# The second layer's film, shifts and bounds between the last output sums of a step, and its weight loads in the middle of one

## Chip, cores and metric

The kernel runs on one core of a Trainium2 chip. The metric is the time of one execution on the device, in microseconds (us), as the median of several runs; a hardware profile of one more execution shows where the time goes.

## What is computed

Two layers of linear attention with a conditioned output stage ("film") are applied to x, 16 sequences of 512 rows of 512. Cut to one layer:

```python
xn = layernorm(x) * g + b
q, k, v = xn @ Wq + bq, xn @ Wk + bk, xn @ Wv + bv    # k masked to -inf, v to 0
q = softmax(q, within a head)                         # 16 heads in layer 0, 8 in layer 1
k = softmax(k, over the rows)
y = q @ (k.T @ v)                                     # per head
scale, shift = split(silu(cond) @ W_emb + b_emb)      # one row of 1024 per sequence
h = layernorm(y) * (1 + scale) + shift
x = x + silu(h) @ W_out + b_out
```

The second layer takes the first one's x and has weights of its own.

## The kernel before

All products are made of float16 halves: each float32 operand is scaled by a power of two and split into a high and a low half, and three products (high x high, high x low, low x high) are summed in PSUM. The scale of a weight needs the largest absolute value of its columns ("bound"), brought across the partitions by a small product with TensorE (`column_max`, PSUM bank `SPARE`) and then a few one-column operations on VectorE (`largest`, `power` and the store of `gs`: `weight_scale`). After that ScalarE writes the high half and the scaled weight (`split_weight`, eight instructions), and GpSimd the low half (`weight_lo`, four).

The work is a chain of 33 steps. A unit is one sequence of one layer: units 0 to 15 are the first layer, 16 to 31 the second. Step u makes keys, queries and values of unit u (A in the code), and attention, y, film and output of unit u-1 (Bu, v = u-1), and it normalizes the input of unit u+1 (N). Every engine has its own instruction stream, written out in this order by hand, and steps 18 to 29 are a loop; the engines meet by semaphores. TensorE's order within a step: keys 0, attention, keys 1, ys 0, keys 2, ys 1, keys 3, ys 2, queries 0, ys 3, then values and queries in turn, then the four output products. Keys, queries and values go through three PSUM banks in turn, so a product waits until VectorE or ScalarE have read the bank of three products before.

VectorE's order (`step`, line 1124 on): statistics of the next x, key_max 0, As lo (the low half of the attention matrix, which the ys need; its high half, As hi, is ScalarE's), key_max 1, then per tile the statistics of y, film_a, film_b, query and value work, silu; at the end `written(0)` to `written(3)`, each an output evacuation `output(t)` that waits for an output product. In steps whose next unit belongs to the first layer, `written(2)` also holds `all_masked`, which waits for the mask row that GpSimd prepares (`mask_add`) at the end of its step.

SP issues all transposes by DMA (x, h, query and Ks, the transposed keys that attention reads), then the film row of the sequence (gb) and four stores of the result, one behind the other, each after a wait. ScalarE issues the loads of the second layer's weights, 1 MB each. The second layer's bias row of the output (bo) is loaded by SP at the end of step 15, and GpSimd's four residual sums at the start of step 16 wait for it. At a step's start GpSimd makes these sums, then x_std, y_std(0) (whose yr_std film_b(0) on VectorE takes), the low halves and query norms.

The second layer's preparation is spread over steps 2 to 16 by dictionaries called `extras`: for a step's number, what to add at a named place (`also(name)`). On VectorE "start" is ahead of the first statistics, "key1" behind key_max(1), and "late" ahead of written(0). On ScalarE "key1" is behind key_exp(1), "end" behind the last q_hi. On TensorE "query0" is behind ys(3). film_read adds the bias to the film products; film_rows_first and film_rows_second make the film rows and their bound, film_scale scales them; weight_shift centres a weight; weight_bound takes its bound.

Of the kernel before, what the change touches and what calls it, by code (L numbers as in the profile page):

```python
# [31 lines left out]
FILM, VAL = 4, 5  # L32
# [5 lines left out]
def build(nc, x, cond, mask0, mask1, w, vec, out):  # L38

    with ExitStack() as ctx:  # L40
# [546 lines left out]
        def _(act):  # L587
# [45 lines left out]
            def step(u, side, A, Bu, N, extra={}):  # L633
# [12 lines left out]
                def tanh(t):  # L646
                    act.wait_ge(dve_fb, 4 * v + t + 1)
                    if t >= 2 or reused(u, 2):
                        act.wait_ge(dve_h, 4 * v + t - 1)
                    elif t == 0:  # L650
                        act.wait_ge(s_fst, 16)
                    nc.scalar.activation(th[:, t % 2, :], yh[:, t, :], ACT.Tanh, scale=c1(Bu[0], INV + FILM)).then_inc(act_th, 1)

                def h_hi(t):
                    act.wait_ge(dve_h, 4 * v + t + 1)
                    if t >= 2:
                        act.wait_ge(s_ht[t - 2], 16 * v + 16)
                    elif reused(u, 2):
                        act.wait_ge(s_ht[t + 2], 16 * v)
                    nc.scalar.activation(hhl[:, t % 2, HI, :], yh[:, t, :], ACT.Copy).then_inc(act_hhi, 1)  # L660
# [100 lines left out]
                if A:  # L761
# [3 lines left out]
                    q_hi(0)  # L765
                h_hi(1)
                tanh(3)
                if A:
# [41 lines left out]
            def second_weight(m):  # L810
                act.wait_ge(pe_film, 8)
                load_weight(1, m)
# [5 lines left out]
            def plain_step(u, extra={}):  # L818
                step(u, u % 2, unit(u) if u < 2 * B else None, unit(u - 1) if u else None, unit(u + 1) if u < 2 * B - 1 else None, extra)

            extras = {2: {"end": lambda: film_early(0)}, 3: {"key1": lambda: film_early(1), "end": lambda: film_early(2)},
                      4: {"end": film_late},
                      6: {"key1": lambda: second_weight(WK), "end": lambda: second_weight(WQ)}, 7: {"key1": lambda: second_weight(WV)},
                      12: {"end": lambda: split_weight(1, WK)}, 14: {"key1": lambda: split_weight(1, WQ)},
                      15: {"key1": lambda: split_weight(1, WV), "end": last_weight}, 16: {"end": lambda: split_weight(1, WO)}}
            for u in range(18):
# [9 lines left out]
        def _(dve):  # L836
# [178 lines left out]
            def step(u, side, A, Bu, N, extra={}):  # L1015
# [214 lines left out]
                if A:  # L1230
                    query_factor(3)
                    k_lo(3)
                    v_lo(3)
                written(1)
                written(2)
                written(3)

# [50 lines left out]

            def second_film():
                film_read(1, 1)  # L1290
                film(1)

# [20 lines left out]
            def plain_step(u, extra={}):  # L1313
                step(u, u % 2, unit(u) if u < 2 * B else None, unit(u - 1) if u else None, unit(u + 1) if u < 2 * B - 1 else None, extra)

            extras = {5: {"start": lambda: film_read(1, 0)}, 6: {"start": second_film, "key1": lambda: film_scale(1)},
                      8: {"start": second_norm}, 9: {"start": lambda: weight_shift(1, WK)}, 10: {"start": lambda: weight_shift(1, WQ)},
                      11: {"start": lambda: weight_shift(1, WV)}, 12: {"start": lambda: weight_bound(1, WK), "key1": scale_key},
                      13: {"start": lambda: weight_bound(1, WQ), "key1": scale_query},
                      14: {"start": lambda: weight_bound(1, WV), "key1": scale_value},  # L1320
                      16: {"key1": lambda: weight_bound(1, WO), "late": scale_output}}
            for u in range(18):
# [9 lines left out]
        def _(pe):  # L1332
# [48 lines left out]
            def step(u, side, A, Bu, N, extra={}):  # L1381
# [141 lines left out]
                for t in range(NT):  # L1523
                    output(t)

            pe.wait_ge(pool_const, 4)
# [16 lines left out]
            def plain_step(u, extra={}):  # L1543
# [4 lines left out]
                      12: {"key1": lambda: column_max(1, WK)}, 13: {"key1": lambda: column_max(1, WQ)},  # L1548
                      14: {"key1": lambda: column_max(1, WV)}, 16: {"query0": lambda: column_max(1, WO)}}
            for u in range(18):  # L1550
# [40 lines left out]
```

## Time and profile before

| | us |
|---|---|
| median of 3 runs | 1649.08 (1647.66 to 1653.73) |
| the profiled execution | 1642.93 |
| its span, first to last instruction | 1640.7 |
| TensorE busy | 1575.6 (96%) |
| VectorE busy | 1350.1 (82%) |
| GpSimd busy | 1050.1 (64%) |
| ScalarE busy | 819.1 (50%) |
| mean granted TensorE clock | 0.991 of full speed |

PE is TensorE, DVE VectorE, ACT ScalarE, POOL GpSimd; SPq and ACTq are DMA issues by SP and ScalarE. Idle time of an engine that others do not wait for costs nothing; what counts is the time in which the engine that sets the pace waits, and what ended the wait. A time written with a plus, such as +8.6, counts from the first attention product of the step.

### The profile page before, as it was taken

What the parts mean: (1) busy time and instruction counts of PE and PEld (TensorE: products, weight loads), DVE (VectorE), ACT (ScalarE), POOL (GpSimd) and SP (SyncE); (2) the same over time, 40 slices, a digit from 0 to 9 for tenths busy, and PEclk for the clock granted to TensorE, in tenths of its full rate; (3) what the DMA queues carried; (4) which work ended last, traced back from release to release, by engine and by line L of the source; (5) the groups of instructions that cost most, each with busy time, mean ns of one, the idle gap of its engine ahead of it and who ended that gap; (6) DMA issues with size and microseconds to landing.
All of it is one profiled execution on the core that took longest, in us unless ns stands there. A gap on an engine that the chain in (4) does not pass through costs nothing.

```text
span 1640.7 us, 29082 instructions
## 1 busy us (share of the span) xinstructions
PE 1575.6 (96%) x9442; PEld 801.3 (49%) x9442; DVE 1350.1 (82%) x2588; ACT 819.1 (50%) x1460; POOL 1050.1 (64%) x1089
## 2 busy tenths in 40 slices
PE   7889999999999999999998999999999999999995
PEld 3345444544455545454544555555545555555453
DVE  6888787688887978998888988888888888888884
ACT  3654355434554435665546554444555555445541
POOL 3466666565765666767767866676676666666752
PEclk9989999999999999999999999999999999999998
DMA  9447785677856767666676667766766667667534
GB/s 282 98 111 156 179 190 117 159 168 169 173 128 137 160 125 172 125 140 146 154 163 139 146 148 154 160 156 145 166 138 145 147 152 159 156 143 168 115 86 114
DMA packets 598656, 245.67 MB, mean 150 GB/s; under 512 B 544822, under 2 KB 553030, under 8 KB 598556
## 3 DMA queue, kind: packets, MB, share of 16 engines
q1 hardware_dynamic: 591756, 234.98, 64.5%
q10 hardware_dynamic: 6800, 9.44, 1.9%
q8 instruction: 53, 0.87, 0.2%
q14 instruction: 47, 0.39, 0.1%
HBM read 76.44 MB, written 33.69 MB: 67 GB/s over the span
## 4 chain that ended last, share of the span: by engine, by line
PE 74%; DVE 9%; POOL 4%; issue 4%; SPq 4%; DMA 3%; ACT 2%; DVEq 0%; POOLq 0%; ACTq 0%
PE ps L1405 63%; PE ps L1450 5%; PE ps L1467 4%; SPq L287 1%; DVE yh L1049 1%; PE ps L1377 1%; SPq L277 1%; POOL qf L425 1%; DVE ybs L1030 1%; POOL qhl L425 1%; DVE kf L1025 1%; DVE Vs L1105 1%; PE ps L1354 1%; DMA x_mid<-xr 1%; DVE yh L1101 1%
## 5 line engine op out<-in xcount | busy, mean ns | idle before, releaser
L1405 PE MATMUL ps<-wsp,xT 128*128 128x512 f16 x3072 | 680.5, 381 | 18.7 <-DVE Vs L1105 15.5
L1405 PEld LDWEIGHTS ps<-wsp,xT 128*128 128x128 f16 x3072 | 297.2, 98 | 377.0 <-DVE Vs L1105 25.3
L1405 PE MATMUL ps<-xT,wsp 128*128 128x512 f16 x1536 | 352.3, 379 | 1.6 <-DMA xT<-khl 1.3
L1405 PE MATMUL ps<-wsp,hT 128*128 128x512 f16 x1536 | 338.1, 380 | 12.8 <-DMA hT<-hhl 12.8
L425 POOL TENSOR_TENSOR xr<-xin,bo 128x512 f32<-128x512 f32 x128 | 159.2, 1274 | 179.4 <-DMA x_mid<-xr 84.1
L639 ACT ACTIVATE kf<-kf,nkmax 128x512 f32<-128x512 f32 x128 | 92.0, 718 | 345.1 <-DVE nkmax L1025 345.1
L1405 PEld LDWEIGHTS ps<-wsp,hT 128*128 128x128 f16 x1536 | 150.6, 98 | 195.0 <-DMA hT<-hhl 13.4
L1405 PEld LDWEIGHTS ps<-xT,wsp 128*128 128x128 f16 x1536 | 146.2, 98 | 161.3 <-issue 3.0
L425 POOL TENSOR_TENSOR qhl<-qf,qhl 128x512 f16<-128x512 f32 x128 | 153.4, 1198 | 99.2 <-ACT qhl L686 99.2
L425 POOL TENSOR_TENSOR qf<-qf,rq 128x512 f32<-128x512 f32 x128 | 170.6, 1333 | 72.0 <-DVE rq L1089 72.0
L425 POOL TENSOR_TENSOR xh<-xh 128x512 f16<-128x512 f32 x126 | 154.4, 1226 | 81.6 <-ACT xh L631 81.3
L425 POOL TENSOR_TENSOR hhl<-yh,hhl 128x512 f16<-128x512 f32 x128 | 169.9, 1337 | 25.8 <-ACT hhl L660 25.1
L1115 DVE SCALAR_TENSOR_TENSOR xr<-ps,sc,xr 128x512 f32<-128x512 f32 x128 | 95.3, 745 | 88.6 <-PE ps L1405 88.3
L686 ACT ACTIVATE qhl<-qf 128x512 f16<-128x512 f32 x128 | 80.6, 630 | 152.0 <-POOL qf L425 152.0
L644 ACT ACTIVATE qf<-qf,sc 128x512 f32<-128x512 f32 x128 | 91.9, 718 | 119.6 <-DVE qf L1074 119.6
L1025 DVE CUSTOM_DVE_ANT_0 kf<-ps,madd,sc 128x512 f32<-128x512 f32 x128 | 95.8, 748 | 57.1 <-PE ps L1405 42.0
L624 ACT ACTIVATE xh<-xin,xnb,xr_std 128x512 f32<-128x512 f32 x126 | 101.3, 804 | 63.0 <-POOL xnb L461 62.9
L1101 DVE SCALAR_TENSOR_TENSOR yh<-th,yh 128x512 f32<-128x512 f32 x128 | 128.7, 1027 | 0.0
L1065 DVE TENSOR_REDUCE nqmax<-ps 128x16 f32<-128x512 f32 (+1 forms) x128 | 86.9, 679 | 40.4 <-PE ps L1405 37.2
L1467 PEld LDWEIGHTS ps<-As,qT 128*128 128x128 f16 x1536 | 95.6, 98 | 38.5 <-issue 11.1
L1467 PE MATMUL ps<-As,qT 128*128 128x128 f16 x1536 | 106.2, 219 | 8.5 <-issue 8.2
L1049 DVE SCALAR_TENSOR_TENSOR yh<-yh,yr_std,gb 128x512 f32<-128x512 f32 x128 | 107.8, 843 | 7.0 <-POOL yr_std L425 6.9
(143 smaller groups left out, 2018.7 us busy)
## 6 DMA issues: line engine op xcount, KB each, us to landing
gb<-film_rows SPq DMA_DIRECT2D x32, 512.0 KB, 4.7
x_mid<-xr SPq DMA_DIRECT2D x64, 256.0 KB, 5.2
xin<-x_mid SPq DMA_DIRECT2D x16, 1024.0 KB, 5.4
out<-xr SPq DMA_DIRECT2D x64, 256.0 KB, 4.4
xin<-in_x SPq DMA_DIRECT2D x15, 1024.0 KB, 5.4
madd<-in_mask_BxS_ik SPq DMA_DIRECT2D x16, 256.0 KB, 3.5
wsp<-in_L_cond_W_emb ACTq DMA_DIRECT2D x4, 1024.0 KB, 6.1
madd<-in_mask_BxSx_fk SPq DMA_DIRECT2D x16, 256.0 KB, 3.4
```

The source lines that it names most:

```text
L425: return nc.gpsimd.tensor_tensor(o, a, b, op)
L624: nc.scalar.activation(x_full(w, t), xin[side][:, t, :], ACT.Identity, bias=xnb[:, 1, t:t + 1], scale=xr_std[:, t:t + 1]).then_inc(act_xn, 1)
L639: nc.scalar.activation(kf[:, c, :], kf[:, c, :], ACT.Exp, bias=nkmax[:, c:c + 1], scale=-1.0, accum_out=ksum[:, c:c + 1]).then_inc(act_ke, 1)
L644: nc.scalar.activation(qf[:, t % 3, :], qf[:, t % 3, :], ACT.Exp, scale=c1(A[0], CQ)).then_inc(act_qe, 1)
L1025: nc.vector.tensor_tensor_reduce(out=kf[:, c, :], in0=ps[:, bank(order, "k", c), :], in1=madd[:, :], scale=c1(A[0], CK), scalar=FAR, op0=A ...
L1049: stt(yh[:, t, :], yh[:, t, :], yr_std[:, t:t + 1], gb[:, 1, :], ALU.mult, ALU.add).then_inc(dve_fb, 1)
L1065: nc.vector.reduce_max(nqmax[:, t, 0:HEADS[A[0]]], heads(ps[:, bank(order, "q", t), :], A[0]), AX.X, negate=True).then_inc(dve_qmax, 1)
L1101: stt(yh[:, t, :], th[:, t % 2, :], 1.0, yh[:, t, :], ALU.add, ALU.mult).then_inc(dve_h, 1)
L1115: stt(xr[1 - side][:, t, :], ps[:, YBANK[t], :], c1(Bu[0], CO), xr[1 - side][:, t, :], ALU.mult, ALU.add).then_inc(dve_o, 1)
L1405: last = mm(ps[:, into, :], stationary(a, k), moving(b, k), start=(n == 0), stop=(n == 11))
L1450: last = mm(ps[:, TAIL, P * c:P * c + P], st[:, a, t, P * c:P * c + P], mv[:, b, t, P * c:P * c + P], start=(n == 0), stop=(n == 11))
L1467: last = mm(ps[:, YBANK[t], P * c:P * c + P], qT[:, a, c, P * t:P * t + P], As[:, b, c, :], start=(n == 0), stop=(n == 2))
```

## The change

ScalarE gets a place "middle", behind h_hi(1), and five loads go there from "end". VectorE gets places "written1" and "written2", behind written(1) and written(2). What stood at the "start" of step u goes to "written2" of step u-1; the second layer's film is cut in two, at "written1" and "written2" of step 5. In step 16 the bound of the output weight goes from "key1" to "written1", and its scale from "late" to "written2". TensorE's column maximum for it goes from behind ys(3) to behind the fourth output product.

```diff
@@ ScalarE, step @@
                 h_hi(1)
+                also("middle")
                 tanh(3)
@@ ScalarE, places @@
-            extras = {2: {"end": lambda: film_early(0)}, 3: {"key1": lambda: film_early(1), "end": lambda: film_early(2)},
-                      4: {"end": film_late},
-                      6: {"key1": lambda: second_weight(WK), "end": lambda: second_weight(WQ)}, 7: {"key1": lambda: second_weight(WV)},
+            extras = {2: {"middle": lambda: film_early(0)}, 3: {"key1": lambda: film_early(1), "middle": lambda: film_early(2)},
+                      4: {"middle": film_late},
+                      6: {"key1": lambda: second_weight(WK), "middle": lambda: second_weight(WQ)}, 7: {"key1": lambda: second_weight(WV)},
                       12: {"end": lambda: split_weight(1, WK)}, 14: {"key1": lambda: split_weight(1, WQ)},
-                      15: {"key1": lambda: split_weight(1, WV), "end": last_weight}, 16: {"end": lambda: split_weight(1, WO)}}
+                      15: {"key1": lambda: split_weight(1, WV), "middle": last_weight}, 16: {"end": lambda: split_weight(1, WO)}}
@@ VectorE, step @@
                 written(1)
+                also("written1")
                 written(2)
+                also("written2")
                 written(3)
@@ VectorE, film in two parts @@
-            def second_film():
+            def film_first():
                 film_read(1, 1)
-                film(1)
+                film_rows_first(1)
+
+            def film_second():
+                film_rows_second(1)
+                spread_max(1, FILM)
@@ VectorE, places @@
-            extras = {5: {"start": lambda: film_read(1, 0)}, 6: {"start": second_film, "key1": lambda: film_scale(1)},
-                      8: {"start": second_norm}, 9: {"start": lambda: weight_shift(1, WK)}, 10: {"start": lambda: weight_shift(1, WQ)},
-                      11: {"start": lambda: weight_shift(1, WV)}, 12: {"start": lambda: weight_bound(1, WK), "key1": scale_key},
-                      13: {"start": lambda: weight_bound(1, WQ), "key1": scale_query},
-                      14: {"start": lambda: weight_bound(1, WV), "key1": scale_value},
-                      16: {"key1": lambda: weight_bound(1, WO), "late": scale_output}}
+            extras = {4: {"written2": lambda: film_read(1, 0)}, 5: {"written1": film_first, "written2": film_second},
+                      6: {"key1": lambda: film_scale(1)}, 7: {"written2": second_norm},
+                      8: {"written2": lambda: weight_shift(1, WK)}, 9: {"written2": lambda: weight_shift(1, WQ)},
+                      10: {"written2": lambda: weight_shift(1, WV)}, 11: {"written2": lambda: weight_bound(1, WK)},
+                      12: {"key1": scale_key, "written2": lambda: weight_bound(1, WQ)},
+                      13: {"key1": scale_query, "written2": lambda: weight_bound(1, WV)},
+                      14: {"key1": scale_value}, 16: {"written1": lambda: weight_bound(1, WO), "written2": scale_output}}
@@ TensorE @@
                 for t in range(NT):
                     output(t)
+                    also(f"output{t}")
...
-                      14: {"key1": lambda: column_max(1, WV)}, 16: {"query0": lambda: column_max(1, WO)}}
+                      14: {"key1": lambda: column_max(1, WV)}, 16: {"output3": lambda: column_max(1, WO)}}
```

VectorE at the end of step 5 and the start of step 6, before (xr<-ps is an output evacuation, nan<-madd is all_masked, wsp here are the film rows, xbs<-xin the statistics of x):

```order
L1115 SCALAR_TENSOR_TENSOR xr<-ps,sc,xr 128x512 x2
L1011 TENSOR_REDUCE nan<-madd 128x1
L1013 TENSOR_SCALAR nan<-nan 128x1
L1115 SCALAR_TENSOR_TENSOR xr<-ps,sc,xr 128x512
L948 TENSOR_TENSOR wsp<-ps,wsp 16x512
L952 MEMSET sc 128x1
L954 TENSOR_TENSOR wsp<-wsp 16x512
L955 TENSOR_TENSOR wsp<-wsp 16x512
```

The same place after, where the first four film rows stand ahead of output 2, and the rest, which opens with the row of line 966, ahead of output 3:

```order
L1116 SCALAR_TENSOR_TENSOR xr<-ps,sc,xr 128x512
L949 TENSOR_TENSOR wsp<-ps,wsp 16x512
L953 MEMSET sc 128x1
L955 TENSOR_TENSOR wsp<-wsp 16x512
L956 TENSOR_TENSOR wsp<-wsp 16x512
L957 TENSOR_TENSOR wsp<-wsp 16x512
L1116 SCALAR_TENSOR_TENSOR xr<-ps,sc,xr 128x512
L1012 TENSOR_REDUCE nan<-madd 128x1
L1014 TENSOR_SCALAR nan<-nan 128x1
L966 SCALAR_TENSOR_TENSOR wsp<-wsp 16x512
```

The film's rows now stand on both sides of all_masked, and output 3 comes behind all of them.

TensorE in step 16, before (ps<-spread,part is the column maximum, ps<-wsp,xT queries and values, ps<-wsp,hT the output products, ps<-xT,wsp keys, ps<-Vs,Ks the attention of step 17):

```order
L1467 MATMUL ps<-As,qT 128x128 x12
L1364 MATMUL ps<-spread,part 128x128
L1405 MATMUL ps<-wsp,xT 128x512 x84
L1405 MATMUL ps<-wsp,hT 128x512 x48
L1405 MATMUL ps<-xT,wsp 128x512 x12
L1450 MATMUL ps<-Vs,Ks 128x128 x48
```

And after:

```order
L1475 MATMUL ps<-As,qT 128x128 x12
L1413 MATMUL ps<-wsp,xT 128x512 x84
L1413 MATMUL ps<-wsp,hT 128x512 x48
L1372 MATMUL ps<-spread,part 128x128
L1413 MATMUL ps<-xT,wsp 128x512 x12
L1458 MATMUL ps<-Vs,Ks 128x128 x48
```

The column maximum moved behind the last of the 48 output products. On VectorE the rows at the end of step 16, after, show what waits for it (kam<-wsp is the bound, sc<-ps takes the maximum, gs is the scale that ScalarE's split waits for):

```order
L1116 SCALAR_TENSOR_TENSOR xr<-ps,sc,xr 128x512
L881 TENSOR_REDUCE kam<-wsp 128x4
L851 TENSOR_REDUCE sc<-kam 128x1
L852 TENSOR_SCALAR spread<-ident,sc 128x128
L1116 SCALAR_TENSOR_TENSOR xr<-ps,sc,xr 128x512
L858 TENSOR_REDUCE sc<-ps 128x1
L863 TENSOR_SCALAR sc<-sc 128x1
L864 TENSOR_SCALAR sc<-sc 128x1
L865 TENSOR_SCALAR sc<-sc 128x1
L866 TENSOR_SCALAR sc<-sc 128x1
L909 TENSOR_SCALAR gs<-mhalf,sc 128x4
```

The bound stood in the middle of step 16 and the scale ahead of its first output evacuation; now they frame the third.

## Rows read from the trace of the kernel before

**Rows 1.** Windows from attention to attention, steps 16, 17: busy per engine, PEclk, DMA.

```profile
850.50:903.73 53.23, 49.10 (x290) 24.65 (x291) 41.61 (x81) 28.25 (x50) 32.72 (x35) 0.97 0.67 146
903.73:950.53 46.80, 46.80 (x289) 24.09 (x288) 39.88 (x73) 23.75 (x42) 35.78 (x37) 1.00 0.66 151
```

**Rows 2.** List of waits, attention's line: total us, times, longest.

```profile
PE ps L1450 <- DMA Ks<-khl: 6.0, 4, 2.1
```

**Rows 3.** Timeline, TensorE: start, duration, instruction, in brackets the wait before.

```profile
359.35 0.83 PE L1467 MATMUL ps<-As,qT 128*128 128x128 f16 x12 [3.55 <-issue]
...
507.95 0.83 PE L1467 MATMUL ps<-As,qT 128*128 128x128 f16 x12 [0.46 <-issue]
...
678.59 10.53 PE L1405 MATMUL ps<-wsp,xT 128*128 128x512 f16 x48 [1.13 <-DVE Vs L1105]
...
872.84 2.76 PE L1405 MATMUL ps<-wsp,xT 128*128 128x512 f16 x12 [1.01 <-DVE qf L1074]
878.73 12.22 PE L1405 MATMUL ps<-wsp,xT 128*128 128x512 f16 x48 [3.12 <-DVE Vs L1105]
```

**Rows 4.** Instructions of tile Ks from 388 to 405, end of step 6: landing.

```profile
DMA to landing us min/median/max: 3.3/3.5/7.8
```

**Rows 5.** Timeline, end of step 6: ScalarE and its load; SP's transposes.

```profile
378.96 0.63 ACT L660 ACTIVATE hhl<-yh 128x512 f16<-128x512 f32 x1
...
386.96 0.62 ACT L660 ACTIVATE hhl<-yh 128x512 f16<-128x512 f32 x1
...
394.12 0.39 ACTq L785 DMA_DIRECT2D wsp<-in_L_cond_Wq  x1
...
383.39 1.28 SPq L299 DMA_TRANSPOSE hT<-hhl  x1
...
397.32 4.40 SPq L287 DMA_TRANSPOSE qT<-qhl  x1
```

**Rows 6.** Timeline, VectorE, end of step 5 and start of step 6.

```profile
345.17 0.75 DVE L1115 SCALAR_TENSOR_TENSOR xr<-ps,sc,xr 128x512 f32<-128x512 f32 x1 [1.57 <-PE ps L1405]
347.15 0.69 DVE L1011 TENSOR_REDUCE nan<-madd 128x1 f32<-128x512 f32 x1 [1.23 <-POOL madd L446]
...
348.60 0.67 DVE L948 TENSOR_TENSOR wsp<-ps,wsp 16x512 f32<-16x512 f32 x1
...
351.40 0.68 DVE L965 SCALAR_TENSOR_TENSOR wsp<-wsp 16x512 f32<-16x512 f32 x1
...
354.54 1.27 DVE L988 BATCH_NORM_STATS2 xbs<-xin 128x6 f32<-128x512 f32 x2
```

**Rows 7.** Timeline, VectorE, steps 16 and 17.

```profile
866.62 0.75 DVE L1049 SCALAR_TENSOR_TENSOR yh<-yh,yr_std,gb 128x512 f32<-128x512 f32 x1 [2.20 <-POOL yr_std L425]
...
893.61 0.28 DVE L857 TENSOR_REDUCE sc<-ps 128x1 f32<-128x128 f32 x1
...
895.01 0.75 DVE L1115 SCALAR_TENSOR_TENSOR xr<-ps,sc,xr 128x512 f32<-128x512 f32 x1
...
901.35 0.75 DVE L1115 SCALAR_TENSOR_TENSOR xr<-ps,sc,xr 128x512 f32<-128x512 f32 x1 [1.84 <-PE ps L1405]
...
915.07 0.75 DVE L1049 SCALAR_TENSOR_TENSOR yh<-yh,yr_std,gb 128x512 f32<-128x512 f32 x1
```

**Rows 8.** Timeline, ScalarE, then GpSimd, steps 16 and 17.

```profile
900.40 2.55 ACT L616 ACTIVATE wsp<-wsp,gs 128x512 f32<-128x512 f32 x4
...
906.61 0.78 ACT L736 ACTIVATE As<-ps 64x256 f16<-64x256 f32 x2 [0.97 <-PE ps L1450]
...
859.05 4.95 POOL L425 TENSOR_TENSOR xr<-xin,bo 128x512 f32<-128x512 f32 x4 [8.06 <-DMA bo<-in_L_cond_b_out]
...
903.04 4.51 POOL L425 TENSOR_TENSOR wsp<-wsp 128x512 f16<-128x512 f32 x4 [1.76 <-ACT wsp L616]
907.51 4.94 POOL L425 TENSOR_TENSOR xr<-xin,bo 128x512 f32<-128x512 f32 x4
```

**Rows 9.** Timeline, SP, end of step 15.

```profile
851.95 0.94 SPq L409 DMA_DIRECT2D bo<-in_L_cond_b_out  x1
```

## The prediction

> **What bounds the kernel now.** I read first the busy time by step, between two starts of the attention products: an undisturbed step is 46.80 us long and TensorE is busy for all of it (the second line of [rows 1]). So only time in which TensorE waits can be won, and the next views are the list of waits and TensorE's timeline. The waits in steps 2 to 17 are of three kinds. Four, in all 6.0 us, stand before the attention of steps 3, 4, 7 and 16 and end with the landing of a Ks transpose [rows 2]. One of 3.55 us stands before the first ys product of step 6, and one of 0.46 us at the same place in step 9. The rest end with a VectorE evacuation in the middle of a step: 1.13 us in step 12, 1.01 and 3.12 us in step 16 [rows 3]. Step 16 is 53.23 us long: 46.80, 0.26 for its column maximum, and 6.17 of loss. Of these, 1.7 us are the clock: the 48 products behind the 3.12 us wait took 12.22 us, those behind the wait of step 12 took 10.53 [rows 3], and the mean granted clock of the step is 0.97 [rows 1], so after that wait it fell for a few us to the lower level (1.2 GHz).
>
> **The loads moved to the middle.** In step 6 the 1 MB load of Wq starts at 394.12, behind ScalarE's last instruction. The last Ks transpose then takes 7.8 us to land, where the median is 3.5 [rows 4], and the next transpose holds SP for 4.40 us, to 401.7, where others take 1.28 [rows 5]. Attention waits for the slowest Ks. With the load in the middle the last Ks transpose lands undisturbed and the 6.0 us go. What is late next: the load meets the transposes of the middle. It kept SP until 7.6 us after its issue. Its new place in step 6 is behind h_hi(1), 378.96; the second h transpose was issued 4.4 us later, at 383.39, so it may slip by 3.2 us, and h_hi(3) at 386.96, which waits for it, had 0.3 us to spare (383.39 + 3.3 = 386.7) [rows 4, 5]. Queued behind h_hi(3) on ScalarE are query_exp(3), k_hi(3), q_hi(2) and q_hi(3); for these wait the last query parts of GpSimd, then mask_add, and for that all_masked on VectorE, which already waits 1.23 us there [rows 6]. What a late start of VectorE costs, step 9 shows: 2.7 us of shifts ahead of it, 0.46 us on TensorE [rows 3]. I take 0.4 us for each of the five loads: 2.0 back. Bounds: nothing back; or 1.4 each (7.0), if the last Ks transpose slips past its slack. **Loads: -4.0 us, from -6.0 to +1.**
>
> The Trainium skill ("DMA: Bandwidth & Descriptors", section "Issuing engines are not separate DMA queues") says that DMAs of any engine run on the same 16 DMA engines and interleave. By that rule the load hurts whatever it overlaps, so a move alone could return the same 6 us elsewhere; the landing times of [rows 4] agree that it hurts, and whether anyone waits in the new place is a matter of the slack above.
>
> **The second layer's film.** Now it takes VectorE from 348.60 to 354.54, of which the first part (to 351.40) is 2.80 us and the second 3.14 [rows 6], all of it ahead of step 6's statistics and of As lo, for which the 3.55 us wait stands. After the change the first part fills the wait of 1.57 us ahead of output 2 and the 1.23 us ahead of all_masked: 2.80 of 2.80, hidden. The second part stands behind all_masked. There output 3 had no wait at all: it lies between all_masked (from 347.15, 0.8 us) and the film read at 348.60. So nothing hides the 3.14 us: they delay output 3, then step 6 as before. As lo comes 2.8 us earlier, and 3.55 - 2.8 = 0.75 us of wait is left. **Film: -2.8 us, from -3.55 to 0.**
>
> **Film read, norm vectors, shifts and bounds of steps 4 to 13.** The title puts them between the last output sums, but in first-layer steps all_masked has used up that gap [rows 6]. They only change places with output 3: VectorE comes to the statistics of the next step at the same time. Output 3 and its store are up to 3 us later; GpSimd takes the fourth residual sum some 4 us after its first, so that is a us of delay at most, in a chain with more slack. **0 us, from -1 to +1.**
>
> **Step 16, first half.** The bound leaves the middle. That alone is worth nothing: VectorE stood idle for 2.20 us behind it, waiting for yr_std from GpSimd [rows 7], because GpSimd waited 8.06 us, until 859.05, for the new bo row [rows 8]. SP issued bo at 851.95 [rows 9], behind a transpose held up by the W_out load and behind four stores. Relative to attention (850.50) bo was issued at +1.45 and landed at +8.55. With W_out loaded earlier the issue comes at +0.2 (without the delay) to +1.5 (late again by a slipped middle), the landing, for which 5 to 7.1 us stand between an ordinary store and this row, at +5.2 to +8.6; I take +6.8. Film_b(0) follows 7.57 us behind the landing (866.62). In step 17 it starts at 915.07, +11.34, and TensorE just doesn't wait [rows 1, 7]: from this point on each us costs one. (Step 16: 16.12 - 11.34 = 4.8, against 1.01 + 3.12 + 0.26 seen.) So 6.8 + 7.6 - 11.4 = 3.0 us of loss without a drop of the clock, where 6.17 were. **Step 16: -3.1 us, from -4.8 to 0.**
>
> **Step 16, end, and step 17.** The scale of W_O ran from 893.61 to 895.01 [rows 7], 1.4 us that nobody waited for, and ScalarE split W_O (2 x 2.55 us) as soon as it came to it, to 902.95 [rows 8]. Now its column maximum stands behind TensorE's fourth output product. Output 3 began at 901.35, so the maximum is there at about 901.6, the scale is out 1.3 us later, and the split runs from 903.0 to 908.1: 5.1 us late. Queued behind it on ScalarE are key_exp(0) and As hi, which started at 906.61: now at 909.0, which holds the first ys product for about 1.7 us. On GpSimd the low half of W_O (4.51 us from 903.04) and the four residuals (4.94 us from 907.51) [rows 8] follow with no idle time between, then x_std, y_std(0), and on VectorE film_b(0). The whole chain slips by 5.1 us: film_b(0) at 920.1, which is +16.1 from an attention that starts 0.26 later. By the rule of step 16 that costs 16.1 - 11.4 = 4.7 us in step 17 (the 1.7 are part of it), 6.4 if the clock falls too. **Step 17: +4.7 us, from +3.4 (some slack that I don't see) to +6.4.** The bound at written(1) ends before that maximum can run, so it costs nothing.
>
> **Sum.** -4.0 - 2.8 + 0 - 3.1 + 4.7 = -5.2 us. The profiled execution took 1642.93 us and becomes about 1637.7. It is 6 us shorter than the median of the three runs (1649.08, 1647.66 to 1653.73), so the same difference gives 1649.1 - 5.2 = 1643.9 as the time: 0.3% less, within 0.5% (8.2 us), about what a measurement of this kernel can tell from no change.
>
> **Rivals.** (a) All that is moved is really hidden: loads -6.0, film -3.55, step 16 -4.8, and step 17 +4.7: -9.7 us, 1639.4. For it: in the profile h_hi(3) of step 6 did not wait for the h transpose. Against: the 0.3 us of h_hi(3). (b) The shifts and bounds gain as the title has it: their waits (0.46 in step 9 and like ones in 10 and 11, 1.13 in step 12 and what is like it in 13 and 14, some 3 us) go on top of my sum: -8.3 us, 1640.8. Against it: the all_masked row. (c) Slower: the loads in the middle hold the second h transpose, through h_hi(3) and GpSimd also the last query and key parts, and attention waits as before. This decides from a slip of 3 us: +1 for the loads, step 16 gains nothing since bo is as late as before, film -2.8, step 17 with a drop of the clock +6.4: +4.6 us, 1653.7; where output products also wait for h, 2 us in each of two steps or more, over +8.2. (d) The W_O split is hidden: step 17 costs nothing and the sum is -9.9, 1639.2. Against it: film_b(0) waits for this very chain, and step 16 shows what such a delay does.
>
> **How the numbers follow.** Forecast (between -8.2 and +2) 0.62; (a) 0.10; (b) 0.08; (d) 0.08; (c) 0.12, of which a third is past +8.2. (a) and (d) lie past -8.2, and of (b) a half: faster 0.22, slower 0.04, within 0.5% 0.74. The range must hold (a), (b) and (d), down to 1639.2 less a little for the scatter of a median of three (1.4 us below it in the runs shown), and of (c) the larger part above: 1637 to 1653.
>
> **What would show it.** Steps 3, 4, 7 and 16 without a wait for Ks; step 6 with 0.5 to 1 us before ys; steps 9 to 14 as before; output 3 late by the extra's length; in step 16 GpSimd's first residual at +6 to +8; in step 17 the split ending near +4, film_b(0) at +16, and 4 to 5 us of TensorE waits. It is wrong if step 17 has no waits, or if there are waits of over 1 us ahead of output products in steps 2, 3, 4, 6 and 15.

## The result, and the profile after

| | us |
|---|---|
| median after, 6 runs | 1638.72 (1637.53 to 1639.50) |
| median before, 6 runs beside them | 1649.04 (1646.12 to 1653.73) |
| ratio, 95% interval | 0.9936 (0.9922 to 0.9951) |
| profiled execution after; its span | 1639.50; 1637.6 |

The change gains 10.3 us, 0.64%, and the whole interval lies below 1: twice the -5.2 us that were forecast, and outside "within 0.5%". The two profiled executions differ by only 3.4 us (1642.93 and 1639.50): the profile of before was one of its quickest executions, that of after the longest of its six. What the profile of before lacked is found below. Two executions of the experiments below, one of 4296.33 us (the output weight's part alone) and one of 5912.89 us (shifts and bounds alone), were disturbed; the ratios leave them out, the medians count them.

The list of waits of TensorE after, first four lines (total us, times, longest). The line of [rows 2] is gone: attention waits for no Ks.

```profile
PE ps L1413 <- DVE Vs L1106: 18.1, 13, 5.3
PE ps L1413 <- DMA hT<-hhl: 12.9, 1, 12.9
PE ps L1475 <- issue: 6.2, 8, 1.6
PE ps L1537 <- DMA af<-in_L_cond_norm_bias: 4.7, 1, 4.7
```

Windows from attention to attention, steps 6, 16 and 17 after, columns as in [rows 1]:

```profile
345.63:394.47 48.84, 47.36 (x291) 24.41 (x290) 44.23 (x89) 24.69 (x44) 31.92 (x33) 1.00 0.76 185
838.42:892.36 53.94, 50.23 (x292) 24.98 (x290) 42.40 (x84) 25.19 (x46) 34.65 (x36) 0.94 0.64 146
892.36:946.73 54.37, 50.18 (x289) 24.63 (x288) 40.35 (x75) 27.56 (x49) 36.00 (x37) 0.94 0.57 133
```

Step 6 was 53.03 us and is 48.84. Step 16 was 53.23 and is 53.94, step 17 was 46.80 and is 54.37. TensorE's timeline after, the waits in these steps, columns as in [rows 3]:

```profile
352.62 0.83 PE L1475 MATMUL ps<-As,qT 128*128 128x128 f16 x12 [1.33 <-issue]
...
860.07 2.76 PE L1413 MATMUL ps<-wsp,xT 128*128 128x512 f16 x12 [0.59 <-DVE qf L1075]
...
865.96 13.39 PE L1413 MATMUL ps<-wsp,xT 128*128 128x512 f16 x48 [3.13 <-DVE Vs L1106]
...
898.28 0.83 PE L1475 MATMUL ps<-As,qT 128*128 128x128 f16 x12 [0.49 <-issue]
...
914.65 2.76 PE L1413 MATMUL ps<-wsp,xT 128*128 128x512 f16 x12 [0.58 <-DVE qf L1075]
...
920.54 13.41 PE L1413 MATMUL ps<-wsp,xT 128*128 128x512 f16 x48 [3.12 <-DVE Vs L1106]
```

The 48 products that take 10.53 us undisturbed took 13.39 and 13.41: about 1 us before the end of both waits of 3.1 us the granted clock fell to 1.2 GHz, for 6.8 us, and the windows show a mean of 0.94. In [rows 3] it was 12.22, a fall of 3.4 us.

VectorE's timeline, end of step 5 and start of step 6, the counterpart of [rows 6]:

```profile
339.00 0.67 DVE L949 TENSOR_TENSOR wsp<-ps,wsp 16x512 f32<-16x512 f32 x1
339.77 1.33 DVE L955 TENSOR_TENSOR wsp<-wsp 16x512 f32<-16x512 f32 x1
341.14 0.98 DVE L956 TENSOR_TENSOR wsp<-wsp 16x512 f32<-16x512 f32 x1
342.05 0.67 DVE L957 TENSOR_TENSOR wsp<-wsp 16x512 f32<-16x512 f32 x1
342.76 0.75 DVE L1116 SCALAR_TENSOR_TENSOR xr<-ps,sc,xr 128x512 f32<-128x512 f32 x1
343.43 0.68 DVE L1012 TENSOR_REDUCE nan<-madd 128x1 f32<-128x512 f32 x1
...
347.14 0.74 DVE L1116 SCALAR_TENSOR_TENSOR xr<-ps,sc,xr 128x512 f32<-128x512 f32 x1
347.80 1.27 DVE L989 BATCH_NORM_STATS2 xbs<-xin 128x6 f32<-128x512 f32 x2
```

Both waits of [rows 6], 1.57 and 1.23 us, are filled. The second part of the film, in the rows left out, still stands ahead of output 3 and of the statistics.

ScalarE, then GpSimd, then SP, end of step 15 to step 17, the counterpart of [rows 8, 9]:

```profile
891.31 2.56 ACT L610 ACTIVATE wsp<-wsp,gs 128x512 f16<-128x512 f32 x4 [5.78 <-DVE gs L909]
893.78 2.54 ACT L616 ACTIVATE wsp<-wsp,gs 128x512 f32<-128x512 f32 x4
896.93 0.76 ACT L736 ACTIVATE As<-ps 64x256 f16<-64x256 f32 x2
...
846.27 4.95 POOL L425 TENSOR_TENSOR xr<-xin,bo 128x512 f32<-128x512 f32 x4 [4.75 <-DMA bo<-in_L_cond_b_out]
...
896.40 4.51 POOL L425 TENSOR_TENSOR wsp<-wsp 128x512 f16<-128x512 f32 x4 [7.64 <-ACT wsp L616]
900.87 4.95 POOL L425 TENSOR_TENSOR xr<-xin,bo 128x512 f32<-128x512 f32 x4
...
839.47 0.92 SPq L409 DMA_DIRECT2D bo<-in_L_cond_b_out  x1
```

ScalarE waited 5.78 us for the scale (gs), and GpSimd 7.64 us for the split. The four residuals start at +8.51 of step 17 where they started at +3.78. The bo row of step 16 was issued at +1.05 and landed at +7.85.

The loads in the middle. ScalarE's load of W_out in step 15 and h_hi(3), then SP's transposes behind the load:

```profile
817.59 0.37 ACTq L786 DMA_DIRECT2D wsp<-in_L_cond_W_out  x1
...
826.39 0.63 ACT L660 ACTIVATE hhl<-yh 128x512 f16<-128x512 f32 x1 [0.58 <-DMA hT<-hhl]
...
820.76 2.32 SPq L277 DMA_TRANSPOSE Ks<-khl  x1
823.18 1.26 SPq L299 DMA_TRANSPOSE hT<-hhl  x1
```

One transpose holds SP for 2.32 us in place of 1.28, and h_hi(3) waits 0.58 us for an h transpose, the place where the prediction saw 0.3 us of slack. TensorE has no wait behind the load, nor one for Ks: step 15 is 48.86 us, where it was 51.08.

### The profile page after: what moved, and what is told of

It is laid out like the page before. It is cut to its first block, busy times and chain, and to the rows that moved or that the text cites. A ratio compares the mean times of both kernels' runs of the same rounds, so it can differ in the third digit from the quotient of the medians.

```text
span 1637.6 us, 29084 instructions
## 1 busy us (share of the span) xinstructions
PE 1582.1 (97%) x9442; PEld 803.2 (49%) x9442; DVE 1347.9 (82%) x2588; ACT 818.5 (50%) x1460; POOL 1048.1 (64%) x1089
## 4 chain that ended last, share of the span: by engine, by line
PE 77%; DVE 8%; POOL 5%; issue 4%; DMA 2%; ACT 2%; SPq 1%; DVEq 0%; POOLq 0%; ACTq 0%
PE ps L1413 67%; PE ps L1458 5%; PE ps L1475 4%; DVE yh L1050 1%; DMA xT<-xh 1%; POOL qhl L425 1%; PE ps L1385 1%; POOL qf L425 1%; POOL wsp L425 1%; POOL xr L425 1%; DVE ybs L1031 1%; PE ps L1362 1%; DVE Vs L1106 1%; DVE yh L1102 1%; POOL hhl L425 1%
```

## The experiments

Theory: the four parts add up as the prediction has them, loads and film gain, the shifts give nothing, and the output weight costs in step 17 because its split is late. The rivals are its (a), (b) and (d); (c), slower, is out with the result. Microseconds "by time" are the ratio less one, times 1648.

**The two kernels again.** Both unchanged, for what one execution hides.

> The kernel before, unchanged, to see what separates its profiled execution (1642.9 us) from its timed ones (median 1649.0, 1646.1 to 1653.7). Theory A (the waits of TensorE set the clock): executions differ in how often the clock falls behind a wait; a trace near 1649 us shows two to four more stretches at the lower clock between steps 2 and 17 than the one at 1642.9 (which has one of 3.4 us), at 1.7 us for 3.4 us of it, and the mean granted clock is below 0.991. Theory B (something outside the clock, such as DMA landing times): same clock, longer waits for Ks.

> The changed kernel, unchanged, beside the next two on one chip. In its first trace step 17 lost 7.6 us to the late split of the output weight, but leaving that part of the change out gave only 0.9929 against 0.9936. Theory A (step 17's loss is there in every execution, and the trace of the first was a lucky one elsewhere, mostly in the clock of steps 1 to 3): ratio 0.995 to 0.998 here and 5 us or more above the next kernel. Theory B (the loss is partly bound to the chip or the execution): 0.9936 again, and only 1 to 2 us above the next kernel.

Before: 1648.21, ratio 1.0006 (0.9991 to 1.0021). After: 1639.52, ratio 0.9949 (0.9933 to 0.9965), so the gain is 8.4 us here. In this second trace of before TensorE waited 4.19 us ahead of the first ys of step 6, not 3.55, the clock fell behind it, and the step took 54.73 us. That is one fall more between steps 2 and 17, where theory A had two to four, and the waits for Ks are 0.6 us longer in all (theory B). Its step 16, on the other hand, took 51.47 us, 1.8 less than in the first trace, with 2.84 us of waits in place of 4.13: the bo row landed in 5.3 us and not in 7.0. In the second trace of after the clock stayed up behind the wait of step 16 and fell more briefly in step 17 (TensorE's timeline):

```profile
866.84 10.53 PE L1413 MATMUL ps<-wsp,xT 128*128 128x512 f16 x48 [3.11 <-DVE Vs L1106]
...
918.58 12.22 PE L1413 MATMUL ps<-wsp,xT 128*128 128x512 f16 x48 [3.15 <-DVE Vs L1106]
```

The same wait cost 2.86 us of clock in one execution and none in another: steps 16 and 17 were 53.94 and 54.37, and 50.98 and 53.21. A single trace does not give the size of such a term.

**The loads alone.**

```diff
                 h_hi(1)
+                also("middle")
                 tanh(3)
...
-            extras = {2: {"end": lambda: film_early(0)}, 3: {"key1": lambda: film_early(1), "end": lambda: film_early(2)},
+            extras = {2: {"middle": lambda: film_early(0)}, 3: {"key1": lambda: film_early(1), "middle": lambda: film_early(2)},
```

(and the places of film_late, Wq and W_out likewise)

> Only the five 1 MB loads go to the middle; VectorE and TensorE as before. The difference by step of the two profiles says -1.8 (step 2), -0.8 (3), 0 (4), -1.8 (6), -0.6 (7), -2.2 (15): 6 to 7 us less than before, ratio 0.996, with no wait for Ks before attention. Rival: the gain of these steps needs the moved VectorE work as well; then under 3 us, and waits for Ks or behind them in steps 7 and 16 stay.

1639.83, ratio 0.9947 (0.9928 to 0.9967): -8.7 us by time, more than the -4.0 of the prediction and the 6 to 7 expected here. No wait for Ks is left, so the rival, under 3 us, is out. In its step 6 the film, still at "start", took longer, and the clock fell for the first ys products (TensorE's timeline):

```profile
357.02 1.44 PE L1468 MATMUL ps<-As,qT 128*128 128x128 f16 x12 [4.20 <-issue]
```

**The film alone.**

```diff
-            extras = {5: {"start": lambda: film_read(1, 0)}, 6: {"start": second_film, "key1": lambda: film_scale(1)},
+            extras = {4: {"written2": lambda: film_read(1, 0)}, 5: {"written1": film_first, "written2": film_second}, 6: {"key1": lambda: film_scale(1)},
```

(and the places written1 and written2 and the film's two parts, as in the change)

> Only the second layer's film goes between the output sums of steps 4 and 5; all else as before. My sum: the wait ahead of the first ys product of step 6 falls from 3.55 to 0.75 us, 2.8 us less in a trace, ratio 0.998. Rival (clock): the wait of 3.55 us is long enough to lower the clock in many executions, so that timed runs gain 1.7 to 2.9 us more, 4.5 to 6 us in all, ratio 0.997.

1644.16, ratio 0.9984 (0.9971 to 0.9998): -2.6 us by time. Step 6 took 50.98 us, 2.05 less than in the profile of before, and TensorE's wait in it was:

```profile
357.86 0.83 PE L1473 MATMUL ps<-As,qT 128*128 128x128 f16 x12 [2.05 <-issue]
```

The two theories, ratio 0.998 and 0.997, both lie in or at the interval; by time the runs do not decide between them. For the rival speaks that the clock fell in step 6 in four of the five traces with the film at its old place, and in none of the nine with it moved.

**Shifts and bounds alone.**

```diff
-                      11: {"start": lambda: weight_shift(1, WV)}, 12: {"start": lambda: weight_bound(1, WK), "key1": scale_key},
+                      10: {"written2": lambda: weight_shift(1, WV)}, 11: {"written2": lambda: weight_bound(1, WK)},
+                      12: {"key1": scale_key, "written2": lambda: weight_bound(1, WQ)},
```

(and second_norm, the other shifts and bounds likewise)

> The kernel before with one part alone: the second layer's norm vectors, shifts and bounds of Wk, Wq and Wv stand between the last output sums of the step before, behind all_masked. Theory A (all_masked has used up that gap, so they only change places with output 3): steps 9 to 14 as before within 0.3 us each, ratio 1.000, from 0.999 to 1.001. Rival (b) of the prediction (their waits of some 3 us in all go): 0.998, steps 9 to 14 shorter by 3 us together.

1649.05, ratio 1.0004 (0.9990 to 1.0019). Steps 9 to 14 took 52.06, 51.85, 47.21, 48.69, 47.94 and 49.86 us, where they had taken 52.06, 51.90, 47.25, 48.63, 47.92 and 49.60. Over all 14 traces, steps 8 to 14 together take 349.3 us with these places and 349.3 without. Rival (b) is out. VectorE's timeline around the start of step 9 shows why, first of before (attention starts at 502.06), then of this run (504.53); wsp<-wsp,cols,ps is the shift:

```profile
499.05 0.69 DVE L1011 TENSOR_REDUCE nan<-madd 128x1 f32<-128x512 f32 x1 [1.22 <-POOL madd L446]
499.84 0.74 DVE L1115 SCALAR_TENSOR_TENSOR xr<-ps,sc,xr 128x512 f32<-128x512 f32 x1
503.13 1.28 DVE L988 BATCH_NORM_STATS2 xbs<-xin 128x6 f32<-128x512 f32 x2
...
501.52 0.69 DVE L1011 TENSOR_REDUCE nan<-madd 128x1 f32<-128x512 f32 x1 [1.22 <-POOL madd L446]
502.31 2.71 DVE L871 SCALAR_TENSOR_TENSOR wsp<-wsp,cols,ps 128x512 f32<-128x512 f32 x4
504.94 0.75 DVE L1115 SCALAR_TENSOR_TENSOR xr<-ps,sc,xr 128x512 f32<-128x512 f32 x1
505.60 1.28 DVE L988 BATCH_NORM_STATS2 xbs<-xin 128x6 f32<-128x512 f32 x2
```

In both, all_masked starts at -3.0 after a wait of 1.22 us, and the statistics start at +1.07; only output 3 went from -2.2 to +0.4. This trace also shows what an ordinary execution of a kernel with the film at its old place holds: step 6 took 55.58 us with this row, and the clock stayed low for 6.8 us.

```profile
360.39 1.44 PE L1471 MATMUL ps<-As,qT 128*128 128x128 f16 x12 [4.19 <-issue]
```

**All but the output weight, twice.** The kernel after with its last part undone:

```diff
-                      14: {"key1": scale_value}, 16: {"written1": lambda: weight_bound(1, WO), "written2": scale_output}}
+                      14: {"key1": scale_value}, 16: {"key1": lambda: weight_bound(1, WO), "late": scale_output}}
...
-... 16: {"output3": lambda: column_max(1, WO)}}
+... 16: {"query0": lambda: column_max(1, WO)}}
```

> The whole change but for the output weight: its bound, scale and column maximum stay where they were in step 16. By the two profiles step 17 lost 7.57 us through the late split (4.2 us of waits, 2.9 us of clock), and step 16 won nothing by the moved bound: 46.8 us for step 17 again, 7 to 8 us less than the changed kernel, about 1631 us, ratio to before 0.989. Rival (the lower clock moves elsewhere, or the bound in step 16 mattered): step 16 longer than 53.9 us and a gain of under 4 us over the changed kernel.

> The whole change without the output weight's part, again, for a comparison on the same chip. Theory A: 0.992 to 0.993 of before, 5 us or more below the changed kernel, with 46.8 to 47.3 us for step 17. Theory B: 1 to 2 us below it.

1636.97, ratio 0.9929 (0.9909 to 0.9948), and 1634.69, ratio 0.9917 (0.9902 to 0.9931). The first missed its forecast of 1631: by the ratios it is only 1.2 us below the first measurement of after, though its trace has what was expected of steps 16 and 17. The second ran beside the kernel after, 1639.52: the output weight's part costs 4.8 us, close to theory A. Step 17 is 47.12 and 46.81 us, as before. Step 16 is 53.67 and 52.09 with 3.3 us of waits each time, where after has 53.94 and 50.98 with 3.7 and 3.6: to take the bound out of the middle wins nothing there.

**The output weight's part alone,** on the kernel before.

> Only the output weight's part: bound behind output 1, scale behind output 2 of step 16, its column maximum behind the fourth output product. The split starts 5.1 us later: by the rule of the prediction film_b(0) of step 17 stands at +16.1 and step 17 loses 4.2 us of waits and 1.7 to 2.9 of clock, step 16 wins at most 0.5 us; 6 to 7 us slower than before, ratio 1.004. Rival: the moved bound frees step 16 by its 3.1 us, and the ratio is 1.002 or less.

1655.57, ratio 1.0043 (1.0022 to 1.0064), slower: +7.1 us by time (3.6 to 10.5). Step 16 took 53.43 us with the bound out of its middle and 53.23 in the profile of before, so the rival is out. Here the clock did not fall in step 17, so its row gives the price of the late split by itself: 51.50 - 46.80 = 4.70 us.

```profile
909.24:960.74 51.50, 47.31 (x289) 23.91 (x288) 40.40 (x75) 27.46 (x49) 36.47 (x37) 1.00 0.59 131
```

**An early bias row,** on the kernel without the output weight's part, then on the kernel after. SP issues bo behind the x transposes of step 15, not behind the stores.

```diff
                     x_move(u + 1, 3, 1 - side)
+                if isinstance(u, int) and u == 15:
+                    sp.wait_ge(pool_xr, 4 * 16)
+                    sp.dma_start(bo[:, :], vec[1]["bo"].rearrange("(a n) -> a n", a=1).to_broadcast((P, D))).then_inc(s_bo, 16)
...
-                if u == 15:
-                    sp.wait_ge(pool_xr, 4 * 16)
-                    sp.dma_start(bo[:, :], vec[1]["bo"].rearrange("(a n) -> a n", a=1).to_broadcast((P, D))).then_inc(s_bo, 16)
```

> As the one without the output weight's part, and the second layer's bias row bo is issued by SP behind the x transposes of step 15 and not behind the stores at its end. If GpSimd's wait for bo is what delays film_b(0) in step 16 (+15.4 in the changed kernel's trace, where no loss begins at +11.4), the first residual starts at about +2 to +3, film_b(0) at +11 to +12, the waits of 0.2 and 3.1 us and the 2.9 us of lower clock go: 6 us less than the kernel without it, ratio to before 0.989. Rival: VectorE with the bound in the middle (2.3 us and its spread) is then what comes last in step 16: 2 to 3 us of the waits stay and the gain is 3 to 4 us.

> The kernel after, and the second layer's output bias row issued behind the x transposes of step 15. Theory A (the loss of step 16 was the late row, that of step 17 the late split, one independent of the other): film_b(0) of step 16 at +13.0 to +13.5, TensorE waits about 1.6 to 2.1 us there instead of 3.7 and the clock does not fall, step 16 at 48.8 to 49.4; step 17 as in the kernel after, 53.2 to 54.4, with film_b(0) at +16.1. Time 2 to 4 us below the kernel after, ratio 0.991 to 0.993. Rival (the wait in step 16 is only moved into step 17): step 17 longer by as much as step 16 is shorter, ratio 0.994.

Without the output weight's part: 1634.19, ratio 0.9917 (0.9899 to 0.9934), level with 1634.69. That is neither the 6 nor the 3 to 4 us of the two theories. Its step 16 took 48.88 us in place of 52.09, with a wait of 1.63: film_b(0) came at +13.45, not at +11 to +12, straight behind VectorE's own work, as the rival had it. But step 14 of the same trace took 51.52 us where the other's took 49.14, with a longer wait (2.36 us, not 1.66) and a fall of the clock; a gain is not resolved by time. On the kernel after: 1636.11, ratio 0.9933 (0.9920 to 0.9946), not told apart from 0.9936 either. TensorE's timeline there:

```profile
868.57 12.22 PE L1414 MATMUL ps<-wsp,xT 128*128 128x512 f16 x48 [2.10 <-DVE Vs L1106]
...
899.73 0.83 PE L1476 MATMUL ps<-As,qT 128*128 128x128 f16 x12 [0.49 <-issue]
...
916.09 2.76 PE L1414 MATMUL ps<-wsp,xT 128*128 128x512 f16 x12 [0.57 <-DVE qf L1075]
...
922.01 8.16 PE L1414 MATMUL ps<-wsp,xT 128*128 128x512 f16 x37 [3.16 <-DVE Vs L1106]
```

The wait of step 16 fell from 3.72 to 2.10 us, and those of step 17 stayed at 4.22: the two losses are independent. The clock fell behind the 2.10 us wait, against what was expected, and not behind the 3.16 us wait, so step 16 took 50.98 us (48.8 to 49.4 expected) and step 17 51.53 (53.2 to 54.4).

**The bound at the end of step 15,** with the bias row early and where it was. In step 15 no all_masked uses up the gap.

```diff
-                      14: {"key1": scale_value}, 16: {"written1": lambda: weight_bound(1, WO), "written2": scale_output}}
+                      14: {"key1": scale_value}, 15: {"written2": lambda: weight_bound(1, WO)}, 16: {"late": scale_output}}
...
-... 16: {"output3": lambda: column_max(1, WO)}}
+... 16: {"query0": lambda: column_max(1, WO)}}
```

> Loads, film and shifts as in the kernel after; the bound of W_O at the end of step 15, between output 2 and output 3, where no all_masked stands; its column maximum in step 16 behind ys(3) and its scale ahead of the last outputs, both as before; the second layer's output bias row issued behind the x transposes of step 15. Theory A (steps 16 and 17 are set by the last of two chains, GpSimd's residuals behind the bias row and VectorE's row with the 2.28 us bound in it; here both are earlier): step 16 at 47.0 to 47.6 us with no wait over 1 us, step 17 at 46.8 to 47.7, time 1.3 us under the kernel that left the bound in the middle of step 16, ratio about 0.990 to 0.991. Rival (a third chain, not VectorE's bound, is what made TensorE wait 1.63 us in step 16 there): step 16 stays at 48.9.

> As the run with the bound in step 15 and the early bias row, but with the bias row where it was, at the end of step 15. Theory A (alone, the place of the bound is worth nothing, since VectorE stands idle for yr_std, and that waits for the bias row): film_b(0) of step 16 at +15.4 from attention, TensorE waits 3.5 to 4 us in its middle, step 16 at 50.8 to 53.9 (by whether the clock falls), ratio about 0.992. Rival (the bound was the later of the two chains): step 16 at 48 to 49.

With the early bias row: **1630.44, ratio 0.9898 (0.9883 to 0.9912)**, the fastest of all, 17 us below before, and the only one whose trace has no fall of the clock in steps 2 to 17. Without it: 1634.99, ratio 0.9925 (0.9909 to 0.9942). By time the first theory for them holds, by the trace not: step 16 was 49.19 us, not 47.0 to 47.6. GpSimd's residuals there waited until +6.20, for the stores of step 15 (GpSimd, then TensorE, with the early row):

```profile
848.08 4.95 POOL L425 TENSOR_TENSOR xr<-xin,bo 128x512 f32<-128x512 f32 x4 [2.24 <-DMA x_mid<-xr]
...
867.75 10.53 PE L1414 MATMUL ps<-wsp,xT 128*128 128x512 f16 x48 [1.93 <-DVE Vs L1106]
```

So a third chain, the stores, took over from both of the named ones. It isn't the one of the rival: in the run that left the bound in the middle, with the 1.63 us wait, the stores landed in 4.6 to 5.0 us and VectorE came last; here they took 6.6 to 6.9. So this pair of traces doesn't show what the bound's place is worth. In the run with the bias row at its old place step 16 took 51.32 us, within its range, but film_b(0) came at +14.52 and the waits were 2.70 us, not +15.4 and 3.5 to 4: the row landed in 5.3 us. VectorE still stood idle for 3.2 us ahead of film_b(0), so GpSimd's chain was the last one, as its theory A says.

**What all the runs give together.** Start of film_b(0) after attention, against all waits of TensorE in that step (us; in step 17 of after 0.49 of them stand ahead of ys, the rest behind film_b(0)):

| step of kernel | film_b(0) | waits |
|---|---|---|
| 17 of before | +11.34 | 0 |
| 17 of loads alone | +11.80 | 0.25 |
| 17 of all but the output weight, early bias | +12.25 | 0.74 |
| 16 of the same | +13.45 | 1.63 |
| 16 of after with early bias | +13.65 | 2.10 |
| 16 of bound in step 15, bias as before | +14.52 | 2.70 |
| 16 of after | +15.43 | 3.72 |
| 17 of after | +16.08 | 4.19 |

One line fits all eight, from six kernels, within 0.2 us: nothing up to about +11.5, then 0.9 us for each us. The other twenty steps 16 and 17 of the 14 traces lie within 0.25 us of it; step 15, where TensorE waits 1.7 to 2.0 us with film_b(0) at +11.20, does not follow it. And in all but the fourth film_b(0) comes 7.56 to 7.58 us behind the first residual. In the fourth (residual at +4.48, film_b(0) 8.97 later) VectorE, with the bound in its row, came last.

## Why the prediction was right and where it missed

**Loads: right in mechanism, under-sized.** Forecast -4.0 with -6.0 as its bound, measured -8.7 by time (-11.9 to -5.4). The term that failed is "0.4 us for each of the five loads: 2.0 back". Nothing came back: behind the loads in the middle, in steps 2, 3, 4, 6 and 15 of after, ScalarE's h_hi waited 0.2 to 1.5 us for an h transpose, and TensorE's timeline has no wait behind a load in any of these steps. The slip was smaller than the 3.2 us taken: SP was held until 5.5 us after the load's issue in step 15 (823.08), not 7.6. Only the three kernels with the early bias row, where the same transpose held SP for 3.6 to 4.1 us, and the one with the bound in step 15 and the row as before have waits behind the load of step 15, of 0.1 to 0.3 us.

Averaged over the 9 traces with the loads moved and the 5 without, step 2 is 1.7 us shorter, step 3 1.1, step 4 0.4 and step 15 2.3, 5.4 in all with nothing in step 7. In step 6 the move is worth 0.4 us with the film at its old place (54.14 against 54.57, the mean of the four traces with loads and film as before) and 2.0 with the film moved (48.96 against 50.98). That makes 5.8 to 7.4 us by the traces, which the interval holds; that the move is worth more than this is not shown. By the Trainium skill ("DMA: Bandwidth & Descriptors", section "Issuing engines are not separate DMA queues") DMAs of all engines interleave on the same 16 DMA engines. The trace agrees: the transpose was held for 2.32 us. Whether that costs was a matter of slack, and the slack was there.

**Film: right in mechanism, and in size by the profile of before.** Forecast -2.8, measured -2.6 by time (-4.8 to -0.3) and -2.05 in the step against the profile of before; against that mean of 54.57 it is -3.6. The wait left ahead of ys is 1.33 us where 0.75 was forecast: the first part took 3.76 us (339.00 to 342.76), not 2.80, since two of its rows took 1.33 and 0.98 us in place of 0.68. So the statistics came 2.2 us earlier (+2.17 for +4.39), and the wait fell by as much. Why the rows are slower wasn't tested; GpSimd was at a row when each of them began (from 339.41 and from 340.65).

**What the profile of before did not show.** Its step 6 took 53.03 us. Three other traces with loads and film as before have 54.73, 54.94 and 55.58: waits of 4.19 us ahead of ys where the profile had 3.55, and a clock that fell behind them. Loads alone left it at 54.14, film alone at 50.98, and the eight traces with both moved lie between 48.62 and 49.43, with no fall in any. With the longer wait goes a slow row on VectorE: in the three traces one of the film's rows took 1.64 us, where all of them took 0.67 to 0.68 in the profile; it began 0.6 to 0.7 us after the start of GpSimd's residual sums, and in the profile 0.16 us before it. The two parts together are worth 5.6 us there by these means, 4.2 by the two profiles. This fall of the clock behind a wait that the change removes is the part of the missing gain that can be placed.

The spans of the traces (1640.7, 1643.8 and 1646.4 with nothing gained; 1637.6 and 1634.9 after) differ by 7.4 us in the mean, against 8.4 and 10.3 by time; the last us or two lie within the intervals and stay open. And 1.1 of the 7.4 us are chance: step 1, which the change doesn't touch, took 50.24 us in both traces of after and the profile of before and 51.92 in the other two with nothing gained, by where a fall of the clock lay.

**Shifts and bounds: right.** 0 us, for the reason given, all_masked: only output 3 moved.

**Step 16: the size missed.** Forecast -3.1, measured +0.7 in the profile and -2.2 in the second trace, against the profile of before; against the mean of both traces of before, 52.35, the two traces of after have a mean of 52.46, so nothing was gained. The zero point of +11.4 and the 7.57 us held. The step that failed is "the landing ...; I take +6.8": it was +7.85. The issue came at +1.05, well within its bounds, but the row took 6.8 us to land although W_out was out of the way. The median of the stores beside it was 6.8 too. So the 7.1 us of before were not the load's doing: the median landing of step 15's stores is 6.7 to 7.1 us in the traces of before, of loads alone, of after and of after with early bias, where that of the stores of steps 11 to 14 is 4.5 to 5.1; and in the second trace of before, with the load still at the end of step 15, it is 5.5. How long they take varied between two executions of one kernel by 1.6 us. "Without a drop of the clock" failed as well, in the profile: wait 3.72 us, 2.86 of clock.

**Step 17: right, to the size of the clock's fall.** Forecast +4.7, or 6.4 with a fall. The part alone, with no fall, gave 4.70; after gave +7.6 and +6.4, of which the waits are 4.2 each time. film_b(0) was forecast at +16.1 and came at +16.08. Rival (d) is out. The ys wait was 0.49 us, not 1.7: As hi started at +4.6, 0.4 us sooner than forecast, and why the rest was covered stays open.

**The sum.** -5.2 was forecast and -8.4 and -10.3 measured: the right way, the wrong size. All but the output weight gave -11.7 and -13.7 us by time where the terms had -9.9, and step 16 was no more than 1.1 us shorter there; the output weight's part cost 4.8 and 7.1 where the term had 4.7. So the loads and step 6 made the difference, and step 16 and the clock in step 17 took part of it back. Rival (a)'s total, -9.7, is the nearest, but one of its reasons falls: step 16 did not gain its 4.8. That nothing of the loads came back it had right; its -3.55 for the film is not told apart from -2.8. The forecast of less than 0.5% was missed. The time, 1638.72, lies in the range, 1.7 us above its lower end, which had been set by rivals (a) and (d) and not by the sum.

## What to carry to other kernels

Move a load to where the transfers around it have slack, and price it by who waits, not by what it overlaps. When a scale is computed later, follow its chain through every engine behind it, here ScalarE's split, GpSimd's low half and residuals, then VectorE; past the point at which TensorE just doesn't wait, each us cost 0.9 here. Before a gain is forecast from one profiled execution, set its time against the median: 6 us below it meant here that a fall of the clock and a slow row, which the change removes, weren't in the trace. And take two traces of each kernel before a step's size is called measured: steps of one kernel differed by 1.7 to 3 us.

## What the runs showed of the hardware

In steps 2 to 17 of the 14 traces, around waits of TensorE between 2.1 and 4.2 us, the granted clock fell to 1.2 GHz for 3.4 or 6.8 us. The falls began between 2.2 us before the end of the wait and 1.0 us behind it, and made 48 products take 11.9 to 12.2 us or 13.4 to 13.5 in place of 10.53. Waits of the same length had no fall in other executions: 3.11, 3.12 and 3.16 us in three (after again in step 16, the output weight's part alone and after with early bias in step 17), and 3.55 us in step 6 of before. Behind the waits below 2.10 us these traces have no fall. What decides at a given length wasn't found.

The stores and the small row issued between steps 15 and 16 took 6.0 to 7.3 us to land in most traces (the first store 5.4 to 6.7), and 4.6 to 5.6 in three (before again, all but the output weight with early bias, bound in step 15 with the bias as before), under like orders around them. What decides between the two wasn't found, and it is worth more than a us in step 16: 2.84 us of waits against 4.13 in two executions of before.
